# Scale and shift of the experts' norm: from weights and bias columns to the turned rows

**Profiler page.** How to read it: one execution, slowest core, us unless ns; L and a number is a source line. 1 busy time by engine, 2 the same in 40 slices (tenths; PEclk the granted TensorE clock), 3 DMA queues, 4 the chain that set the end, 5 groups by cost and what they waited for, 6 DMA issues and landing times.

```text
span 813.5 us, 16957 instructions
## 1 busy us (share of the span) xinstructions
PE 655.8 (81%) x5410; PEld 456.7 (56%) x5410; DVE 548.4 (67%) x1541; ACT 454.7 (56%) x1212; POOL 418.0 (51%) x385
## 2 busy tenths in 40 slices
PE   1588776776748579999989999998999999999950
PEld 0345464773325345565545665654566689998950
DVE  6989963826776777888888787846555444444428
ACT  2543312681648488998988997974342244444420
POOL 4884100661377769987767766745000055454530
PEclk9888975555969879999999998999999999999985
DMA  8134000000014887448565430002000022222229
GB/s 278 36 110 108 17 27 0 0 1 7 18 39 162 230 194 133 68 74 109 78 88 86 65 51 2 2 2 104 1 1 1 20 66 68 75 68 66 67 86 271
DMA packets 77798, 58.56 MB, mean 72 GB/s; under 512 B 6688, under 2 KB 73760, under 8 KB 77472
## 3 DMA queue, kind: packets, MB, share of 16 engines
q1 hardware_dynamic: 73312, 48.69, 27.4%
q0 software_dynamic: 4416, 8.99, 3.5%
HBM read 34.82 MB, written 22.83 MB: 71 GB/s over the span
## 4 chain that ended last, share of the span: by engine, by line
PE 40%; DVE 25%; issue 11%; ACT 10%; POOL 7%; DMA 5%; SPq 1%; POOLq 0%; DVEq 0%; ACTq 0%
PE PS L938 6%; PE PS L930 6%; DVE PS L1593 5%; PE PS L909 4%; PE PS L872 3%; PE PS L873 3%; PE PS L634 2%; ACT SM L1110 2%; POOL SM L562 2%; PE PS L811 2%; DVE ACC L1699 2%; DVE NM L1595 2%; POOL x_sorted L534 2%; PE PS L801 2%; DMA y_by_choice<-BIG,DSTI 2%
## 5 line engine op out<-in xcount | busy, mean ns | idle before, releaser
L1110 ACT ACTIVATE SM<-PS,NM 128x128 f32<-128x128 f32 x512 | 156.1, 383 | 28.6 <-DVE NM L1595 27.8
L581 POOL DMA_INDIRECT y_by_choice<-BIG,DSTI x72 | 69.1, 959 | 154.4 <-DVE BIG L1693 139.2
L562 POOL TENSOR_TENSOR SM<-SM,M 128x512 f32<-128x512 f32 x86 | 109.6, 1277 | 41.5 <-ACT SM L1118 31.7
L1176 ACT ACTIVATE BIG<-PS,B1C 128x256 f32<-128x256 f32 x144 | 63.7, 473 | 80.0 <-PE PS L930 80.0
L1593 DVE COPY_PREDICATED PS<-M,PS 128x512 f32<-128x512 uint32 x120 | 82.8, 690 | 36.6 <-PE PS L801 36.3
L1595 DVE TENSOR_REDUCE NM<-PS 128x4 f32<-128x512 f32 x128 | 88.5, 691 | 4.4
L466 POOL TENSOR_TENSOR RS<-VE,MH 128x8 f32<-128x8 f32 (+1 forms) x25 | 41.3, 1657 | 96.5 <-DVE VE L1214 71.3
L811 PE MATMUL PS<-M,SM 128*128 128x128 f32 x512 | 86.8, 294 | 0.0
L534 POOL DMA_INDIRECT x_sorted<-BIG,PJI x64 | 65.1, 1017 | 39.9 <-DVE PJI L1530 23.4
L1118 ACT COPY SM<-PS 128x512 f32<-128x512 f32 x128 | 78.2, 611 | 4.1 <-PE PS L811 2.9
L938 PE MATMUL PS<-BIG 128*128 128x128 f32 x576 | 70.8, 276 | 1.5 <-DVE BIG L1693 1.5
(11 more groups left out here) (295 smaller groups left out, 1327.7 us busy)
## 6 DMA issues: line engine op xcount, KB each, us to landing
x_sorted<-SM SPq DMA_DIRECT2D x7, 715.0 KB, 5.4
BIG<-x_sorted SPq DMA_DIRECT2D x37, 130.0 KB, 2.2
BIG<-y_by_choice SPq DMA_DIRECT2D x16, 256.0 KB, 5.3
BIG<-k_parts SPq DMA_DIRECT2D x28, 144.0 KB
q_parts<-SM SPq DMA_DIRECT2D x8, 384.0 KB, 3.4
k_parts<-R SPq DMA_DIRECT2D x8, 384.0 KB, 3.4
BIG<-q_parts SPq DMA_DIRECT2D x32, 96.0 KB
BIG<-k_parts SPq DMA_DIRECT2D x32, 96.0 KB
```

Of the source, the lines that this page charges most:

```text
L562: nc.gpsimd.tensor_tensor(PC4[i % R3], PT4[i % R3], m2["maskcur"].unsqueeze(1).broadcast_to([P, HQ, P]), ALU.mult).then_inc(pc_ready, 1)
L581: pool.indirect_dma_start(y_dram, bass.IndirectOffsetOnAxis(ap=DSTI[:, t:t + 1], axis=0), YB[t], None).then_inc(y_sent[t], 16)
L1110: last = A(P4[i % R3][:, h, :], PSQ[i % 2][:, h, P:2 * P], ACT.Exp, bias=NM[:, i % 2, h:h + 1])
L1176: A(HE[:, f, :], bank[f][:, 0:BW], ACT.Gelu, bias=B1C[:, e * NF + f:e * NF + f + 1]).then_inc(act_ready, 1)
```

**Starting point.**

- median of 3 runs: 816.44 us
- the profiled execution: 815.29 us, span 813.5 us
- busy: TensorE, VectorE, ScalarE, GpSimd: 655.8, 548.4, 454.7, 418.0 us
- granted clock of TensorE, mean: 0.889 of full speed
- stages, by the trace: attention about 305 to 550 us, feed-forward 545 to 645, experts 645 to 790
- chain that ended last, by engine: PE 40%, DVE 25%, issue 11%, ACT 10%, POOL 7%, DMA 5%

**Task.**

```python
B, S, D, E, H, K = (4, 256, 128, 8, 512, 2)      # rows here: 2 x 2048
def _ln(x, scale, bias):
    m = jnp.mean(x, axis=-1, keepdims=True)
    v = jnp.mean(jnp.square(x - m), axis=-1, keepdims=True)
    return (x - m) * jax.lax.rsqrt(v + EPS) * scale + bias
...
def expert(ls, lb, W1, B1, W2, B2):
    h = jax.nn.gelu(_ln(xf, ls, lb) @ W1.T + B1, approximate=False)
    return h @ W2.T + B2
```

**Modification.** ScalarE now copies each block's turned rows from PSUM to SBUF, as an Identity activation with the expert's scale and shift as per-partition columns. VectorE's copies, its scalings of W1, the 64 one-column matmul instructions (32 columns, two passes each) and VectorE's additions of the bias columns are gone; the Gelu takes the given bias. TensorE waits for the weights as loaded instead of as scaled.

```diff
--- before.py
+++ after.py
@@ -337,9 +337,7 @@
         idx_ready, y_copied, y_sent, y_in = sem("idx_ready"), sem("y_copied"), [sem(f"y_sent{t}") for t in range(BT)], [sem(f"y_in{g}") for g in range(NG)]
         out_ready = sem("out_ready")
         y_seen, loads_seen = sem("y_seen"), sem("loads_seen")
-        B1C = sb("B1C", [P, E * NF])
         BLR = sb("BLR", [P, E])
-        w1_scaled = sem("w1_scaled")
         gap_ready, gap_exp = sem("gap_ready"), sem("gap_exp")
         up_ready, act_ready, dn_ready = sem("up_ready"), sem("act_ready"), sem("dn_ready")
         st_out = sem("st_out")
@@ -347,12 +345,6 @@
 
         N = NT * NQ
         LAG_SUMS, LAG_HEADS, LAG_PROJ, LAG = 6, 7, 8, 11
-
-        assert E * NF == NT
-
-        def bias_columns(c):
-
-            return range(2 * c - NT, 2 * c - NT + 2) if c >= NT // 2 else ()
 
 
         EARLY_ROWS = 48
@@ -846,15 +838,7 @@
 
             def out_proj(c):
                 pe.wait_ge(aoTs_ready, c + 1)
-                last = mm(bank[7][:, 0:P], aoT[c % 2], m2["Wo"], start=True, stop=True)
-
-                for j, n in enumerate(bias_columns(c)):
-                    e, f = n // NF, n % NF
-                    if f == 0:
-                        pe.wait_ge(ld_w1, 16 * (e + 1))
-                    last = mm(bank[7][:, P + j:P + j + 1], MW1[:, e, f * P:(f + 1) * P], co["elb"][:, e:e + 1],
-                              start=True, stop=True)
-                last.then_inc(at_ready, 1)
+                mm(bank[7][:, 0:P], aoT[c % 2], m2["Wo"], start=True, stop=True).then_inc(at_ready, 1)
 
 
             def ff_turn(g):
@@ -920,7 +904,7 @@
             pe.sem_inc(dn_ready, 1)
             pe.wait_ge(xi_ready, 16)
             turn_block()
-            pe.wait_ge(w1_scaled, E)
+            pe.wait_ge(ld_w1, 16 * E)
             pe.wait_ge(ld_w2, 16)
             for e in range(E):
                 with pe.Fori(ends[e], ends[e + 1]) as k:
@@ -1170,10 +1154,14 @@
             act.sem_inc(act_ready, 1)
             for e in range(E):
                 with act.Fori(ends[e], ends[e + 1]) as k:
+
+                    act.wait_ge(x_turned, k + 1)
+                    A(XTS, bank[4][:, 0:BW], ACT.Identity, bias=co["elb"][:, e:e + 1],
+                      scale=co["els"][:, e:e + 1]).then_inc(xT_ready, 1)
                     act.wait_ge(dn_ready, k * BT + 1)
                     for f in range(NF):
                         act.wait_ge(up_ready, k * NF + (f + 1))
-                        A(HE[:, f, :], bank[f][:, 0:BW], ACT.Gelu, bias=B1C[:, e * NF + f:e * NF + f + 1]).then_inc(act_ready, 1)
+                        A(HE[:, f, :], bank[f][:, 0:BW], ACT.Gelu, bias=co["b1"][:, e * NF + f:e * NF + f + 1]).then_inc(act_ready, 1)
 
         @block.vector
         def _(dve):
@@ -1608,10 +1596,6 @@
 
             def residual(c):
                 dve.wait_ge(at_ready, c + 1)
-                cols = bias_columns(c)
-                if cols:
-                    a, b = cols[0], cols[-1] + 1
-                    st(V.tensor_tensor(B1C[:, a:b], bank[7][:, P:P + b - a], co["b1"][:, a:b], ALU.add))
                 V.tensor_tensor(XN[:, c, 0:C], XN[:, c, 0:C], bank[7][:, 0:P], ALU.add).then_inc(x3_done, 1)
 
             def x3_statistics(c):
@@ -1661,16 +1645,12 @@
                                         ALU.mult).then_inc(gu_used, 1)
                 if g >= 1:
                     ff_add(g - 1)
-                if g < E:
-
-                    V.tensor_scalar(MW1[:, g, :], MW1[:, g, :], co["els"][:, g:g + 1], None, ALU.mult).then_inc(w1_scaled, 1)
             dve.wait_ge(ff_used, NG)
 
             dve.wait_ge(ld_b2, 16)
             dve.sem_inc(y_copied, 1)
             dve.sem_inc(idx_ready, 1)
             dve.wait_ge(x_turned, 1)
-            V.tensor_copy(XTS, bank[4][:, 0:BW]).then_inc(xT_ready, 1)
             V.tensor_copy(IDT[:, :, :], XI[:, :, C:XW]).then_inc(xi_used, 1)
             for e in range(E):
                 with dve.Fori(ends[e], ends[e + 1]) as k:
@@ -1678,8 +1658,6 @@
                     dve.wait_ge(idx_ready, k * (3 + BT) + 1)
                     V.tensor_copy(IDN[:, :, :], XI[:, :, C:XW]).then_inc(xi_used, 1)
                     dve.wait_ge(xi_used, k + 2)
-                    dve.wait_ge(up_ready, k * NF + NF)
-                    V.tensor_copy(XTS, bank[4][:, 0:BW]).then_inc(xT_ready, 1)
 
                     V.tensor_scalar(DST[:, :, 0], IDT[:, :, 1], float(e), float(NTOK), ALU.not_equal, ALU.mult).then_inc(idx_ready, 1)
                     dve.wait_ge(idx_ready, k * (3 + BT) + 2)
```

**Estimate beforehand.** Attention was taken as a chain through nearly full engines, once per chunk, and the experts as paced by TensorE. 816.44 - 6.4 us from attention, with zero for feed-forward and experts, gave about 810.0 us, range 806.5 to 814.0.

**Effect.** Change in run time: -1.2%.

The kernel after takes 806.49 us (median of 4 runs, 803.59 to 807.04), the kernel before 816.8 (4 runs, 814.08 to 817.87): ratio 0.9883, 95% interval 0.9858 to 0.9908, so 7.5 to 11.6 us less. The two traces differ by 8.2 us in span (813.5 and 805.3); the run-to-run spread of each kernel is about 4 us, so runs differ a little from any one trace.

A forecast was written before the change was run, and what follows sets the result against it.

The forecast's parts named there:

- 0.40 us back in each of 16 chunks, 6.4 us: Second half of attention: without the one-column matmuls a chunk falls from 7.81 to 7.41 us, 6.4 us over 16 chunks.
- the stretch of low clock may grow or shrink: Attention: one late chunk took 10.51 us at granted clock 0.68; that stretch may change, allowed for in the range.
- feed-forward: I count nothing: Feed-forward stage: eight weight scalings leave VectorE, busy 50.44 of 90 us against TensorE's 85.92; gain counted as zero.
- the copy hides in the experts' slack; zero for the 36 blocks: Experts: ScalarE's added copy, about 0.44 us, fits into 1.32 us before TensorE's next block, leaving about 0.9; counted zero.
- The way to slower: Experts: over 0.9 us between last Gelu and copy; at 1.4 TensorE waits 18 us, giving about 828 us; slower 0.06.

**Why the prediction was nearly right, and what it missed.**

The kernel got 10.3 us faster in the median (ratio 0.9883); 6.4 us were forecast, 810.0, with a range whose lower end, 806.5, is where the measured 806.49 lies. The direction and the stage were right; the gain was under-sized. Its one term, 6.4 us, stands against 8.14 us measured in attention, and its two errors have opposite signs: the steady saving was 5.66, and a chunk at low clock, which the sum left out, brought 2.48. That the range reached as far as it had to was in part luck, as some of the gain lies where the change does not explain it (the end of this section).

**Main cause.** In the second half of attention four one-column matmuls (two columns, two passes each) stood in TensorE's stream between the projection of a chunk and the scores for which VectorE waits. With matmuls and additions left out, and the rest as before but for the bias that the Gelu takes, the kernel took 809.17 us against 816.34 and a chunk 7.41 us in place of 7.82. With the matmuls alone left out a chunk took 7.47, with the additions alone left out 7.75; with the matmuls issued twice 8.26. So 0.35 us of the 0.41 per chunk is TensorE's time, the rest VectorE's addition, and a further four instructions cost 0.44 us.

A one-column product streams one column but still loads 128 columns of weights: the trace has a load of 128x128 for each of the 64 products of 128x1. The Trainium skill, page "TensorE: Matmul & The Clock Gate", section "LDWEIGHTS (loading the stationary operand)", states that a load takes the number of weight columns divided by 1.2, in ns, by which an estimate for 128 is 107 ns. The trace agrees at full clock: the further four instructions cost 0.44 us, 0.11 each, though their records show loads of 192 ns, which overlap (the first four cost less, 0.35 us). At the lower clock it does not: with the matmuls issued twice, those in the stretch from 507.75 to 508.39 us, at a granted clock of 0.50, start 0.21 us apart, and the measurement decides.

**Step "0.40 us back in each of 16 chunks, 6.4 us": right in mechanism, a little too large.** The saving was 0.41 us in a usual chunk. But only 15 intervals lie between the 17th and the last projection; one of them gained 0.34 and one of the last 0.02, and with 0.41 for the slow one the sum is 5.66 us.

**Step "the stretch of low clock may grow or shrink": in the range but not in the sum, and worth 2.5 us between these two traces.** One chunk of the second half took 10.30 us before (10.51 in the forecast, of a stretch slightly longer than the chunk) and 7.41 after, 2.48 us beyond the usual 0.41. TensorE's granted clock was 0.67 of full speed on average there, between its levels of 1.2 GHz (0.5) and 2.4 GHz (1.0), and 1.00 after. In both traces TensorE had idled 1.29 us ahead of this chunk's projection, so that idle alone does not decide it. What decides it the runs do not show. A chunk at reduced clock stands in the second half in all five traces with the columns: the kernel before twice (10.30 and 8.91 us), the kernel after with the columns put back (10.30), the columns twice (10.84) and, at another chunk, the columns without their additions (8.93). It stands there in none of the three without them: the kernel after, and the kernel before without columns, with and without the additions. The cause of the link was not tested. 5.66 and 2.48 are the 8.14 us from the 17th to the last projection.

The 2.5 us are not all a gain of the change. The unchanged kernel's second trace took 115.74 us for this part, and against it the kernel after gains 6.8 us. And a reduced clock does not need the columns: just ahead of the 17th projection, where no kernel has them, a chunk takes 8.67 us at a granted clock of 0.80 in the kernel after and in two traces with columns behind it, against 7.90 at 1.00 in the kernel before. That takes 0.77 us back. From 300 to 600 us the mean granted clock is 0.98 before and after.

**Step "feed-forward: I count nothing": right for the scalings of W1.** A group of 512 rows takes 11.56 us before and after (579.39 to 590.95; 584.04 to 595.60), although VectorE lost a scaling of 0.48 us in each. The scaling is not in the chain that sets this time: between 575 and 600 us before, TensorE makes up 82% of it, two other operations of VectorE 14% and ScalarE 5%. The stage still got 1.07 us longer, at its entry (from the last projection to the start of the second group's last products, 29.51 us before and 30.58 after): there the granted clock stayed low longer (0.74 and 0.70 in two windows of 6 us, against 0.68 in one of 5 us before). The unchanged kernel differs as much between its two traces, 29.51 and 30.87 us, so this loss is not put down to the change.

**Step "the copy hides in the experts' slack; zero for the 36 blocks": right in the steady state.** A usual block takes 3.74 us before and after, the copy ends about 0.87 us ahead of TensorE's need, and ScalarE's extra 14 us of work cost nothing: of its 36 copies TensorE waited for the first alone. The copy's record is 0.56 us where 0.44 was read off Gelus that overlap; but the copy overlaps the last Gelu too and ends 0.46 us behind it, so the forecast slack of 0.9 held. The Trainium skill, page "ScalarE: Activation LUTs", section "What ACT_TABLE_LOAD costs", states that each per-partition column operand adds about 93 ns to an activation. The trace agrees: the Gelu, with one such column, takes 473 ns and the copy, with two, 558, which is 85 more.

The forecast missed the first block: VectorE's copy had waited behind its last feed-forward addition, and ScalarE's does not, so the first product starts 1.14 us after TensorE begins to turn the first block, in place of 1.73, 0.6 us less. With all of the change but attention's part the kernel took 815.31 against 816.34 us, 1.0 us less, an amount that the interval (0.9959 to 1.0011) does not tell from zero.

**The way to slower** (the loop's turn on ScalarE costing more than the slack, and TensorE waiting in each block) did not come about: behind the first block TensorE waited for no copy. Nor did a reload of tables between Identity and Gelu: the trace has one table load of 1.28 us ahead of the experts and none among them. The Trainium skill, page "ScalarE: Activation LUTs", section "Table sets: the hidden batching unit", says that identity is in every set; the trace agrees.

What stays open: the medians differ by 10.3 us and the two traces by 8.2. Run-to-run spread (24 runs of the kernel before span 10 us) can hold that much, and the interval of the ratio, 7.5 to 11.6 us, holds both. Of the 8.2 us of the traces, 5.66 are the steady saving and 0.6 the first block; the reduced clock adds 2.48 and takes back 0.77 and 1.07; the other 1.3 us, in a chunk of the first half and in a few stretched expert blocks among others, are not traced to the change.

**What to carry to other kernels.**

Where several engines are nearly full, price a small operation by where it stands in an engine's stream: four one-column matmuls cost 0.35 us per chunk because the next instructions fed the engine that was waiting, while 36 copies of 0.56 us on ScalarE cost nothing, as they fell into slack of that engine. If some chunks of a loop have the operation and others do not, compare the two in one trace: that difference (0.40 us) was the measured one (0.41). And list the stretches of low granted clock with a term of their own, and compare a second trace of the unchanged kernel before crediting a change with one: here one was worth 2.5 us, two others took 1.8 back, and the unchanged kernel's own traces differ by 1.4 at the same chunk.

**What was not expected of the hardware.**

TensorE's granted clock fell in one chunk of the second half of attention in each of the five traces with the columns and in none of the three without; the cost was 1.1 to 2.6 us. In the first half it fell in the same chunk, without columns, in three of the eight traces, the kernel after among them (0.80 over 8.67 us), and in one of these three also in a chunk with a stall of 4.75 us (0.76). And an unchanged program shows chunks at low clock of different lengths, 10.30 and 8.91 us at the same place in two traces.
